# Attention and mixture-of-experts block: normalisation moved to ACT, PSUM copies and table conversions regrouped in the projection stage

## The edit

- ACT, not DVE, normalises x, as `x * rstd + nm` with `nm = -mean * rstd`. DVE, not ACT, copies the values and the turned x out of PSUM.
- The statistics of x come in four pieces of eight batches, not two of sixteen, placed between the first groups.
- The conversions of the constant tables to bf16 move from DVE to POOL, behind the weights; the selectors `sel` are made by ACT at the end of the first part.
- The output bias is one accumulated pair of products at the end of the first part, not two products ahead of it.
- The loads on the SyncE queue are in another order, and POOL's weight loads wait for the first piece of the context.

```diff
--- before.py
+++ after.py
@@ -217,6 +217,7 @@
         rstd = sb("rstd", [P, NB])
         sd = sb("sd", [P, NB])
         nr = sb("nr", [P, NB])
+        nm = sb("nm", [P, NB])
         eps = sb("eps", [P, 1])
         early = sb("early", [P, XR * 2 * RW])
         negx = sb("negx", [P, 2, P], BF16)
@@ -313,6 +314,8 @@
             "ln_chain", "variances_ready", "root_ready", "xn_ready", "xnT_psum", "xnT_copied", "kv_psum", "q_psum", "hi_ready",
             "lo_ready", "v_ready", "stacked_psum", "stacked_act", "stacked_dve")]
         s_bias = sem("out_bias_rows")
+        (s_stat, s_prep, s_bob, s_cast, s_sel) = [sem(n) for n in (
+            "statistics_ready", "bias_factors", "out_bias_ready", "tables_cast", "selectors_ready")]
         s_spare_pool, s_spare_dve = sem("spare_pool"), sem("spare_dve")
         (s_vz, s_sc, s_nm, s_mT, s_mTc, s_sh, s_pr, s_pv, s_no, s_rd, s_pj, s_x2, s_inv, s_tok, s_pjc) = [sem(n) for n in (
             "v_spread", "scores_psum", "negmax_ready", "maxT_psum", "maxT_copied", "shifted", "probs_ready", "pv_psum",
@@ -349,12 +352,12 @@
 
         @block.sync
         def _(sp):
-            for i in range(2):
-                sp.dma_start(x[:, 8 * i:8 * i + 8, :], xf[:, 8 * i:8 * i + 8, :]).then_inc(s_x[i], 16)
+            sp.dma_start(x[:, 0:8, :], xf[:, 0:8, :]).then_inc(s_x[0], 16)
             sp.dma_start(ctxT[:, 0, :], a["ctxT"][:, 0:GT]).then_inc(s_ctx[0], 16)
+            sp.dma_start(x[:, 8:16, :], xf[:, 8:16, :]).then_inc(s_x[1], 16)
+            sp.dma_start(ctxT[:, 1, :], a["ctxT"][:, GT:2 * GT]).then_inc(s_ctx[1], 16)
             for i in range(2, 4):
                 sp.dma_start(x[:, 8 * i:8 * i + 8, :], xf[:, 8 * i:8 * i + 8, :]).then_inc(s_x[i], 16)
-            sp.dma_start(ctxT[:, 1, :], a["ctxT"][:, GT:2 * GT]).then_inc(s_ctx[1], 16)
             with sp.Fori(1, NG // 2) as h:
                 for k in range(2):
                     sp.wait_ge(s_kv, h * 2 + (k - 1))
@@ -431,6 +434,7 @@
                 raw = a["wgT" if w < 4 else "wuT"]
                 pool.dma_start(stage[:, w % 2], raw[:, (w % 4) * 1024:(w % 4) * 1024 + 1024]).then_inc(s_wraw[w % 2], 16)
 
+            pool.wait_ge(s_ctx[0], 16)
             weights_in(0)
             weights_in(1)
             for w in range(8):
@@ -447,7 +451,15 @@
                     weights_in(w + 2)
             pool.memset(rows[:].rearrange("p r j k c -> p (r j k) c")[:, :, P + 2:RW], 0.0)
 
-            pool.wait_ge(s_set, 3)
+            pool.wait_ge(s_w, 112)
+            pool.tensor_copy(onesb[:], ones[:]).then_inc(s_cast, 1)
+            pool.tensor_copy(upperb[:], upperf[:]).then_inc(s_cast, 1)
+            pool.tensor_copy(maskS[:], maskf[:, 0:4, :]).then_inc(s_cast, 1)
+            pool.tensor_copy(maskT[:], maskf[:, 4:8, :]).then_inc(s_cast, 1)
+            pool.tensor_copy(identb[:], identf[:]).then_inc(s_cast, 1)
+            pool.tensor_copy(ident4[:], maskf[:, 8, :]).then_inc(s_cast, 1)
+
+            pool.wait_ge(s_bob, 1)
             pool.tensor_copy(bobs[:, 0, :], bob[:]).then_inc(s_bias, 1)
             pool.wait_ge(s_bias, 2)
             pool.tensor_tensor(bob[:], bob[:], bobs[:, 0, :], ALU.subtract).then_inc(s_bias, 1)
@@ -461,6 +473,7 @@
             pool.tensor_copy(bobr[32:33, :], bobs[32:33, 1, :]).then_inc(s_bias, 1)
             pool.wait_ge(s_bias, 7)
             pool.tensor_copy(bobr[64:65, :], bob[64:65, :]).then_inc(s_bias, 1)
+            pool.wait_ge(s_bias, 8)
 
             NW = 7
 
@@ -578,15 +591,6 @@
         def _(pe):
 
             pe.wait_ge(s_w, 112)
-            pe.wait_ge(s_set, 1)
-            pe.matmul(M0[:, 0:P], bob[:], wo[:], start=True, stop=True).then_inc(s_setp, 1)
-            pe.wait_ge(s_c, 80)
-            pe.wait_ge(s_set, 2)
-            pe.wait_ge(s_setq, 2)
-            pe.matmul(M0[:, 0:P], ones[:], scratch[:], start=True, stop=True).then_inc(s_setp, 1)
-            pe.wait_ge(s_set, 3)
-
-
             def keys_values(i, count, k):
                 pe.wait_ge(s_ctx[k], count)
                 after(pe, s_lo, i * 2 - 1)
@@ -629,7 +633,9 @@
                 queries(i + 1)
 
             keys_values(0, 16, 0)
+            pe.wait_ge(s_set, 1)
             queries(0)
+            pe.wait_ge(s_c, 80)
             project(0, 16, 1)
             with pe.Fori(1, NG // 2) as h:
                 project(h * 2 - 1, h * 16 + 16, 0)
@@ -640,6 +646,9 @@
             pe.wait_ge(s_stkv, 4 * NG)
             pe.wait_ge(s_v, NG)
             pe.wait_ge(s_lo, 2 * NG)
+            pe.wait_ge(s_prep, 2)
+            pe.matmul(M0[:, 0:P], bob[:], wo[:], start=True, stop=False)
+            pe.matmul(M0[:, 0:P], ones[:], scratch[:], start=False, stop=True).then_inc(s_setp, 1)
 
 
             def bank(u, i):
@@ -663,6 +672,8 @@
             def shift(u):
 
                 pe.wait_ge(s_mTc, u + 1)
+                if u == 0:
+                    pe.wait_ge(s_sel, HG)
                 for g in range(HG):
                     for i in range(2):
                         s = 2 * (u % 2) + i
@@ -674,6 +685,8 @@
             def pv(u):
 
                 b, half = u // 2, u % 2
+                if u == 0:
+                    pe.wait_ge(s_bob, 1)
                 pe.wait_ge(s_pr, u + 1)
                 pe.wait_ge(s_vz, b + 1)
                 for i in range(2):
@@ -689,6 +702,8 @@
             def project_out(b):
 
                 pe.wait_ge(s_no, b + 1)
+                if b == 0:
+                    pe.wait_ge(s_bias, 8)
                 pe.matmul(M1[:, PROJ:PROJ + P], onesb[:], bobr[:], start=True, stop=False)
                 pe.matmul(M1[:, PROJ:PROJ + P], oT[:, b % 2, :], wo[:], start=False, stop=True).then_inc(s_pj, 1)
 
@@ -737,7 +752,7 @@
                 mm.then_inc(s_tT, 1)
 
             pe.wait_ge(s_setq, 5)
-            pe.wait_ge(s_bias, 8)
+            pe.wait_ge(s_cast, 6)
             for i in range(2):
                 for a in range(4):
                     mask(0, i, a, maskS)
@@ -856,18 +871,21 @@
             act.dma_start(stackk[:].rearrange("p a g m -> p (a g m)"), a["stackk"]).then_inc(s_c, 16)
             act.dma_start(stackq[:].rearrange("p a g m -> p (a g m)"), a["stackq"]).then_inc(s_c, 16)
 
-            def root(hf):
-                act.wait_ge(s_var, hf + 1)
-                act.activation(sd[:, 16 * hf:16 * hf + 16], mv[:, 16 * hf:16 * hf + 16, 1], ACT.Sqrt,
+            def root(p):
+                act.wait_ge(s_var, p + 1)
+                act.activation(sd[:, 8 * p:8 * p + 8], mv[:, 8 * p:8 * p + 8, 1], ACT.Sqrt,
                                bias=eps[:, 0:1]).then_inc(s_rt, 1)
 
-            def keys_values(i):
+            def normalise(i):
+                after(act, s_xnT, i)
+                for j in range(GB):
+                    ins = act.activation(xn[:, j, :], x[:, bass.ds(i * GB + j, 1), :].rearrange("p a d -> p (a d)"),
+                                         ACT.Identity, scale=rstd[:, bass.ds(i * GB + j, 1)], bias=nm[:, bass.ds(i * GB + j, 1)])
+                ins.then_inc(s_xn, 1)
+
+            def keys(i):
                 act.wait_ge(s_kv, i + 1)
                 act.activation(hi[:, 0, :], M0[:], ACT.Identity, bias=bias[:, 1:2]).then_inc(s_hi, 1)
-                act.activation(v[:, bass.ds(i * GB, GB), :], M1[:].rearrange("p (b d) -> p b d", b=GB),
-                               ACT.Identity).then_inc(s_v, 1)
-                act.wait_ge(s_xnT, i + 1)
-                act.activation(xnT, PT[:, 0, :], ACT.Identity).then_inc(s_xnTc, 1)
 
             def queries(i):
                 act.wait_ge(s_q, i + 1)
@@ -878,23 +896,43 @@
                     act.wait_ge(s_stk, i * 8 + (4 * w + g + 1))
                     act.activation((qc if w else kc)[:, g, bass.ds(i * GT, GT)], S[:, g, :], ACT.Identity).then_inc(s_stka, 1)
 
-            def project(i):
+            def project(i, last=False):
                 stacked(i, 0)
-                keys_values(i + 1)
+                keys(i + 1)
                 stacked(i, 1)
                 queries(i + 1)
+                if not last:
+                    normalise(i + 2)
 
             act.wait_ge(s_setq, 2)
             root(0)
-            act.wait_ge(s_set, 3)
-            keys_values(0)
+            act.wait_ge(s_stat, 1)
+            normalise(0)
+            act.wait_ge(s_w, 112)
+            keys(0)
             root(1)
+            act.wait_ge(s_set, 1)
             queries(0)
+            normalise(1)
+            act.activation(bob[:], ones[:], ACT.Identity, scale=bias[:, 2:3]).then_inc(s_prep, 1)
+            act.activation(scratch[:], identf[:], ACT.Identity, scale=bias[:, 3:4]).then_inc(s_prep, 1)
+            root(2)
+            act.wait_ge(s_stat, 2)
             project(0)
-            with act.Fori(1, NG - 1) as i:
+            root(3)
+            project(1)
+            act.wait_ge(s_stat, 4)
+            with act.Fori(2, NG - 2) as i:
                 project(i)
+            project(NG - 2, last=True)
             stacked(NG - 1, 0)
             stacked(NG - 1, 1)
```

(113 more changed lines are left out.)

## What the kernel has to compute

```python
# x, ctx: (32, 128, 128) fp32; 16 heads of 8; 8 experts of width 512, top 2
def attention(q, kv):
    query, key_, value = q @ w_q.T + b_q, kv @ w_k.T + b_k, kv @ w_v.T + b_v
    scores = einsum("bhqd,bhkd->bhqk", heads(query), heads(key_)) / sqrt(8)
    attn = softmax(where(causal, scores, -inf))
    return merge(attn @ heads(value)) @ w_o.T + b_o

def moe(t):                                   # t: (4096, 128)
    top_v, top_i = top_k(t @ gate_w.T, 2)
    p = softmax(top_v)
    return sum_over_chosen(p_e * ((silu(t @ wg[e].T) * (t @ wu[e].T)) @ wd[e].T))

x = x + attention(layernorm(x), ctx)
x = x + moe(layernorm(x))
```

## The kernel as it stood

| | us |
|---|---|
| median of 3 runs (lowest, highest) | 493.09 (492.26, 493.34) |
| profiled execution, its own time | 494.6 |
| span of its trace | 492.8 |
| TensorE busy | 386.3 (78%) |
| VectorE (DVE) busy | 362.9 (74%) |
| ScalarE (ACT) busy | 286.5 (58%) |
| GpSimd (POOL) busy | 267.2 (54%) |
| mean granted TensorE clock | 0.924 of full speed |

### Profiler output for the unedited kernel

How to read it: one execution, slowest core, us unless ns; L and a number is a source line. 1 busy time by engine, 2 the same in 40 slices (tenths; PEclk the granted TensorE clock), 3 DMA queues, 4 the chain that set the end, 5 groups by cost and what they waited for, 6 DMA issues and landing times.

```text
span 492.8 us, 19057 instructions
## 1 busy us (share of the span) xinstructions
PE 386.3 (78%) x7098; PEld 302.6 (61%) x7099; DVE 362.9 (74%) x845; ACT 286.5 (58%) x660; POOL 267.2 (54%) x372
## 2 busy tenths in 40 slices
PE   0546688688999999998788878787899899999400
PEld 0322343366777777776676767676788788899400
DVE  4897768568889989889996776777666666666344
ACT  1134347567788776776655666455676766767300
POOL 5599992012335568576564487757754535544400
PEclk9967679879999999999998998999999999999755
DMA  9632229300000001010040012122344211220089
GB/s 256 195 106 74 97 65 214 153 3 5 4 4 5 27 26 37 27 40 25 27 113 25 12 40 69 50 62 83 86 126 110 67 54 54 65 57 28 33 250 267
DMA packets 40605, 37.45 MB, mean 76 GB/s; under 512 B 4208, under 2 KB 35568, under 8 KB 40272
## 3 DMA queue, kind: packets, MB, share of 16 engines
q1 hardware_dynamic: 33104, 21.10, 15.8%
q0 software_dynamic: 5696, 13.64, 8.2%
q10 hardware_dynamic: 1728, 1.62, 1.1%
HBM read 22.65 MB, written 14.78 MB: 76 GB/s over the span
## 4 chain that ended last, share of the span: by engine, by line
PE 31%; issue 18%; DVE 18%; POOL 16%; ACT 7%; DMA 7%; ACTq 1%; DVEq 1%; SPq 0%; POOLq 0%
POOL slots L532 9%; PE R L806 6%; PE R L792 4%; DVE vz L1294 4%; PE R L794 4%; PE R L793 4%; DMA qc<-ys 3%; ACT pr L989 2%; DMA slots<-rows,posi 2%; PE M L682 2%; DVE early L1088 2%; PE M L593 2%; PE M L685 2%; DMA stackq<-in_stackq 2%; POOL x L476 2%
## 5 line engine op out<-in xcount | busy, mean ns | idle before, releaser
L540 POOL DMA_INDIRECT ys<-kc,early x78 | 79.9, 1025 | 65.1 <-ACT kc L996 48.5
L1134 DVE TENSOR_REDUCE negx<-R 128x8 bf16<-128x1024 f32 x64 | 78.0, 1219 | 18.3 <-PE R L660 17.5
L1299 DVE TENSOR_TENSOR pr<-vz,pr 128x512 f16<-128x512 f32 x78 | 54.3, 696 | 42.4 <-ACT pr L989 42.1
L989 ACT ACTIVATE pr<-vz 128x512 f16<-128x512 f32 x78 | 49.1, 630 | 59.5 <-DVE vz L1294 57.8
L532 POOL DMA_INDIRECT slots<-rows,posi x64 | 64.4, 1007 | 27.4 <-issue 16.8
L968 ACT ACTIVATE pr<-R 128x1024 f32<-128x1024 f32 x64 | 65.5, 1024 | 18.6 <-PE R L670 16.3
L806 PE MATMUL R<-wdx,pr 128*128 x936 | 60.0, 222 | 8.0 <-DVE pr L1299 5.9
L1294 DVE SCALAR_TENSOR_TENSOR vz<-R,qc 128x512 f32<-128x512 f32 x78 | 53.7, 688 | 14.0 <-ACT qc L984 10.0
L682 PE MATMUL M<-pr,vz 128*32 128x128 f32 x1024 | 54.6, 283 | 11.0 <-DVE oT L1147 10.8
L806 PEld LDWEIGHTS R<-wdx,pr 128*128 128x128 f16 x936 | 55.6, 99 | 11.3 <-issue 10.4
L685 PE MATMUL M<-pr,oz 128*32 128x128 f32 x1024 | 52.9, 277 | 0.0
(11 more groups left out here) (199 smaller groups left out, 999.8 us busy)
## 6 DMA issues: line engine op xcount, KB each, us to landing
early<-slots SPq DMA_DIRECT2D x39, 132.0 KB, 2.4
qc<-ys SPq DMA_DIRECT2D x16, 256.0 KB, 4.5
slots<-wdx SPq DMA_DIRECT2D x1, 2112.0 KB, 10.4
x<-in_x SPq DMA_DIRECT2D x4, 512.0 KB, 8.2
ctxT<-in_ctxT SPq DMA_DIRECT2D x8, 256.0 KB, 3.5
rows<-in_wgT POOLq DMA_DIRECT2D x4, 512.0 KB, 4.2
rows<-in_wuT POOLq DMA_DIRECT2D x4, 512.0 KB, 4.2
wdx<-in_wdT SPq DMA_DIRECT2D x1, 2048.0 KB, 8.4
```

Of the source, the lines that this page charges most:

```text
L540: pool.indirect_dma_start(out=ys[:, :], out_offset=bass.IndirectOffsetOnAxis(ap=xt[:, ring, h, P:P + 1].bitcast(I32), axis=0), in_=yw[:, r ...
L989: act.activation(hidh[:, 2 * par + hf], hid[:, 2 * par + hf], ACT.Identity).then_inc(s_hh, 1)
L1134: dve.tensor_reduce(negx[:, half, 64 * half:64 * half + 64].rearrange("p (i w) -> p i w", i=2)[:, :, 0:HG], R[:, 2 * (u % 3):2 * (u % 3) + ...
```

## Expected

Bound: the first part, by DVE's normalisations beside POOL, partly the lower clock. Start 20 us, two groups of 9, five of 6.7, tail 3: near 75; POOL 77; scores near 78.5 instead of 94.4, so 477.2 us, range 472.5 to 484.5.

## Measured

Run time went down by 2.9%.

The changed kernel takes 479.25 us (median of 4, 478.31 to 480.28) against 493.21 us for the kernel before on the same chip (492.26 to 493.84): a ratio of 0.971, 95% interval 0.967 to 0.975, or 14 us less. The forecast was 477.2 us with a range of 472.5 to 484.5.

The account below looks back on a forecast made before the run.

Parts of the forecast that it names:

- the four instructions: The four normalisations of a group on DVE while POOL splits weights: 4.19 us, so the next stack waits 3.08 us.
- Groups beside POOL: Groups while POOL splits the feed-forward weights, 12.07 us apart before; five of them forecast at 6.7 us each.
- the loads behind it: Work per group after the change: DVE about 5.3 us and ACT about 5, both under the 6.3 us period.
- The lead-in: Before the first key product at 17.46 us: with the bias products removed, keys could start near 12.5 us.
- The mis-sized term: First two groups: 9 us each, with shorter but more inverse roots on DVE, about 3 us each beside POOL.
- the first stack: Start of the first group on TensorE, estimated near 20 us.
- tail: After the last group, before TensorE is ready for the first scores: 3 us.
- the sum: First group's start, two slow groups, five faster groups and a tail: TensorE ready near 75 us.
- POOL's floor: POOL's weights end at 74.3 us, then six conversions of about 2.6 us hold the first mask until 77 us.
- some slack: Allowance before the first scores, with TensorE ready near 75 us and POOL at 77: start near 78.5 us.
- the granted 0.71: TensorE's lower clock, 0.71 of full, as part of why slow groups follow each other by 12.07 us.
- The other side: ACT becomes every group's link, groups stay 11 to 12 us, POOL's conversions join the path: about 494.5 us; slower 0.03.

## Review

### Why the prediction was right, and which terms were off

**The main cause.** The kernel became 14 us faster because the normalisation of x no longer runs on DVE while POOL (GpSimd) splits the expert weights. Two runs bracket it: with only the normalisation moved to ACT in the old kernel, and the copies of the values and of the turned x moved to DVE in exchange, the time was 480.3 us, nearly all of the gain; with everything else changed but these back in their old places, it was 494.8 us, none of it. Part of the gain came by way of TensorE's clock, as told below.

**Why DVE was slow there.** The forecast took the four instructions at their measured 4.19 us and gave no reason. The reason is POOL: with POOL's weight split cut to a conversion and a fill, and DVE untouched, the same four instructions took 1.10 us once POOL was idle, their groups 6.34 us, and the old kernel ran in 479.2 us. In the timeline of the kernel before, one of them is seen to be held for the length of a POOL instruction:

```profile
44.83 2.12 POOL L444 TENSOR_TENSOR wgl<-rows,wgh 128x1024 f16<-128x1024 f32 x1
```

The same timeline for 46.3 to 46.6 us alone, where DVE's four instructions are not merged into one line:

```profile
44.84 2.19 DVE L1088 TENSOR_SCALAR early<-x,mv,rstd 128x128 f32 x1
```

DVE's instruction starts 0.01 us after POOL's and ends 0.08 us after it (47.03 and 46.95): 2.19 us for work whose median is 0.34 us. The Trainium skill, page SBUF — State Buffer, section "Who interferes with whom", says that DVE in a 2-port performance mode and GpSimd share a port pair as an exclusive lock, and that the one which comes second "fully blocks". The trace agrees in the durations of this pair; which mode DVE was in no trace shows. It does not agree everywhere: beside POOL's scaling, four normalisations together took 1.60 us and were done before POOL was.

```profile
68.14 2.78 POOL L440 TENSOR_SCALAR rows<-rows 128x1024 f32<-128x1024 f32 x1
...
68.43 1.60 DVE L1088 TENSOR_SCALAR early<-x,mv,rstd 128x128 f32 x4
```

So how long DVE is held depends on which POOL instruction it meets, and when: the four took from 1.5 to 4.7 us in the groups of the old kernel that met POOL. What decides it was not tested.

**Groups beside POOL.** The forecast had 6.7 us for them instead of 12.07. The trace has 6.50 us, and full clock from 48 us on; only the first of the five, from 42.71 to 50.07 us, took longer, 7.4 us. This term was right, and so were the loads behind it: DVE was busy 9.78 and ACT 9.27 of 12 us between 48 and 60 us, that is 5.3 and 5.0 us a group, as forecast.

**The lead-in.** Keys were expected at 12.5 us and came at 10.20, where the last weight load landed. But hardly anything was left of this lead, and the run with the normalisation moved and the old lead-in (first key product at 17.26 us) had its first scores at 82.30 us, 0.4 us after the changed kernel's. The DVE copy of the first group's keys comes 11.9 us earlier than before, that of the second group's only 1.7 us. The two kernels' timelines, first before, then after:

```profile
33.08 1.28 DVE L1104 CAST kc<-R 128x512 f16<-128x512 f32 x2
...
39.86 1.29 DVE L1104 CAST kc<-R 128x512 f32 x2 [0.21 <-PE R L621]
```

```profile
21.21 1.29 DVE L1121 CAST kc<-R 128x512 f16<-128x512 f32 x2
...
27.05 1.20 DVE L1092 TENSOR_SCALAR nr<-mv 128x8 f32<-128x8 f32 x1
...
31.04 1.63 DVE L1082 BATCH_NORM_STATS2 stats<-x 128x6 f32<-128x128 f32 x8
...
34.02 1.32 DVE L1095 TENSOR_TENSOR nr<-nr,rstd 128x8 f32<-128x8 f32 x1
35.37 0.17 DVE L1096 TENSOR_TENSOR nr<-nr,rstd 128x8 f32<-128x8 f32 x1
35.57 1.50 DVE L1097 TENSOR_SCALAR nr<-nr 128x8 f32<-128x8 f32 x1
...
38.12 1.27 DVE L1121 CAST kc<-R 128x512 f16<-128x512 f32 x2
```

From 27.05 to 38.1 us DVE does nothing but statistics, and the copy of the second group's keys stands behind them in its queue. TensorE waits, in the changed kernel's list of waits for 26 to 44 us:

```profile
ACT sd L876 <- DVE mv L1085: 5.5, 1, 5.5
...
PE R L622 <- ACT kc L897: 4.9, 1, 4.9
...
PE R L622 <- DVE kc L1121: 4.0, 1, 4.0
```

(the columns are the total, the count and the longest wait in us). The first line says why ACT's key copy was late too: in ACT's order it stands behind the last square root, which waited for DVE's moments of the fourth piece.

**The mis-sized term.** The forecast allowed two groups of 9 us with inverse roots of about 3 us in them. What was too small is the second of these groups. The starts of the key stacks are at 17.32, 25.56 and 42.71 us, so the two groups took 8.2 and 17.2 us: 7.4 us more than forecast. The two inverse roots of that block took 4.0 us (27.05 to 31.04) and 4.7 us (33.38 to 38.12), and the fourth piece's moments between them 2.3 us: 11 us of statistics in one group. TensorE's clock, a granted 0.58 from 36 to 48 us, added about 1 us (its query products at 40.70 us took 2.07 us, those at 49.01 us 1.12). The instructions on 128x8 values are held up too: 1.32 and 1.50 us beside POOL, 0.17 us without. With the last two pieces of the statistics joined the kernel took 477.5 us, beside 479.9 us for the changed kernel on the same chip. Added up along TensorE, the trace has 17.3 us to the first stack (forecast 20), 8.2 + 17.2 us (forecast 18), 33.4 us for the next five groups (forecast 33.5), 4.7 us of tail (forecast 3) and 1.1 us for the bias product at the end, which the sum had left out: 81.9 us, where the sum gave 74.5 and the forecast, with POOL's floor and some slack, 78.5. That the time came out within 2.05 us of the forecast owes something to luck: the slow second group was met in part by the earlier first stack and in part by the 4 us between the sum and the forecast, which stood for other things.

**POOL's floor and the end.** The conversions were forecast to end at 77 us and ended at 78.9: POOL's last weight piece waited 2.0 us for its load, and POOL had begun 0.5 us later (its first scaling starts at 20.12 us, before at 19.58). It was not the last wait: TensorE's own queries, their copies and the bias product, which now stands at the end (80.77 to 81.89 us), came after. The first scores are thus 3.4 us later than forecast and the time 2.05 us longer; the difference of the two lies within the 4 us by which the traces differ after that point.

**The clock.** The forecast named the granted 0.71 as part of the slow groups, and it was. In a slow group of the old kernel, from the start of the key products to ACT's copy of the keys' high half:

```profile
51.24 2.08 PE L593 MATMUL M<-ctxT,wk 128*128 128x512 f32 x2
...
55.06 0.69 ACT L866 ACTIVATE early<-M,bias 128x512 f16<-128x512 f32 x1 [2.96 <-PE M L596]
```

and the same stretch of the changed kernel:

```profile
51.34 1.12 PE L597 MATMUL M<-ctxT,wk 128*128 128x512 f32 x2
...
53.39 0.69 ACT L888 ACTIVATE early<-M,bias 128x512 f16<-128x512 f32 x1
```

That is 3.82 us against 2.05: about 1.8 of the 5.6 us that such a group became shorter went with the clock. The low clock in turn followed from the waits for DVE: it rose where the normalisation was moved, and where POOL's work was cut, with nothing done for the clock itself. A full clock alone does not give the gain: with TensorE kept busy from 24 to 60 us by products that nobody reads, the slow groups of the old kernel fell to between 7.6 and 8.5 us, and at 65 us that run was 5.4 us ahead of the old kernel; the lead was lost again in the next groups, where the clock was lower again and DVE still met POOL, and the kernel took 493.3 us, as before (ratio 1.001). What a full clock through the whole first part would give the old kernel stays open.

**The other side.** That ACT would become the link of every group did not happen: it was busy 9.27 of 12 us between 48 and 60 us, and the groups took 6.50 us.

### What to carry to other kernels

Before moving work, look at how long the same instruction takes beside a busy GpSimd and beside an idle one; if it differs (here 0.34 us against up to 2.29 us), moving it to ACT can be worth far more than its own time. Small DVE instructions put there instead are held up as well (0.17 us against up to 1.50 us here), so their number counts, not their size. An earlier start is worth only what the next queue lets through: follow it to the first instruction that stands behind something else in its engine's order (here the key copy behind 11 us of statistics). A low TensorE clock beside waits can be both a sign of the waits and a cost of its own: compare the same TensorE stretch at either clock (here 3.82 and 2.05 us), and look at the single groups of a run with the clock held up, not at its total time alone.

### What the runs showed of the hardware

- DVE's instructions differ in whether POOL holds them up. The fp32 normalisation took from 0.33 to 2.29 us; single-input arithmetic on 128x8 values (`tensor_scalar`) 0.17 alone and up to 1.50 us beside POOL; instructions with two inputs in SBUF on 128x8 values 0.17 alone and up to 1.32 us beside POOL. The statistics of eight batches took 1.64 us before POOL's split began and 1.63 us beside it; copies out of PSUM (128x512) took 0.68 us either way.
- Beside POOL the same instruction is sometimes held and sometimes not: 2.19 us beside POOL's subtraction at 44.83 us, and four in 1.60 us within POOL's scaling of 2.78 us at 68.14 us.
- ACT's normalisation took 1.63 to 1.65 us for four instructions, before POOL's split began and beside it.
- POOL's own instructions hardly moved: the fp32 scaling took 2.79 us beside the old DVE load and beside the new one.
- The clock could be held at its upper level (granted 1.00, that is 2.4 GHz) through 36 us by extra products in the waits. TensorE's own fp32 key products then took 1.12 us instead of 2.08, and the groups 7.6 to 8.5 us; the time of the kernel stayed the same.
